# Attention on one core: ScalarE's norms and evictions one tile per head, projections one or two heads later, GpSimd's input roots ahead of the residual

## The diff under test

ScalarE's three norms (input, feed-forward input, after attention) and its residual tiles are issued one 128-row tile at a time at different heads; its copies stand at other heads. TensorE turns the input and projects one head later, makes the values one head later ((0, 7) to (1, 0)) and the second projection two heads later; VectorE's low halves move with them. The high and low halves of the feed-forward input move from the end of a batch to head (0, 1) of the next. GpSimd computes the roots for the input norms ahead of the residual, not behind it. No operand, shape or count of the work changes.

```diff
--- before.py
+++ after.py
@@ -319,10 +319,10 @@
...
                 pool.tensor_tensor(tiles, tiles, u[:], ALU.add).then_inc(x1_ready, 1)
+            if live(2) or live(-2):
+                in_roots(b, live)
             if live(-1):
                 add_residual(b - 1)
-            if live(2) or live(-2):
-                in_roots(b, live)
             if live(-1):
...
@@ -345,11 +345,11 @@
...
 
-        def normalise(dst, src, norm, done):
-
-            for i in range(TB):
-                last = act.activation(dst[:, i, :], src(i), ACT.Identity, bias=shift[:, norm, i:i + 1], scale=rstd[:, norm, i:i + 1])
-            last.then_inc(done, 1)
+        def normalise(dst, src, norm, i, done):
+
+            last = act.activation(dst[:, i, :], src(i), ACT.Identity, bias=shift[:, norm, i:i + 1], scale=rstd[:, norm, i:i + 1])
+            if i == TB - 1:
+                last.then_inc(done, 1)
 
...
@@ -382,14 +382,34 @@
...
 
-        def residual(p):
+        def residual(p, i):
 
...
             wait(act, v_ready, cap(p + 2, B))
-            for i in range(TB):
-                tile = col(p * TB + i)
-                last = act.activation(xres[:, i, :], tile_of(x1, p, i), ACT.Identity, bias=shift_x[:, tile], scale=rstd_x[:, tile])
-            last.then_inc(xres_ready, 1)
+            tile = col(p * TB + i)
+            last = act.activation(xres[:, i, :], tile_of(x1, p, i), ACT.Identity, bias=shift_x[:, tile], scale=rstd_x[:, tile])
+            if i == TB - 1:
+                last.then_inc(xres_ready, 1)
+
+        def rows_in(n, roots_of, i):
+
+            wait(act, in_root_done, ROOT_STEPS * (roots_of - FIRST + 1))
+            wait(act, xT_full, n)
+            normalise(xhat, lambda i: tile_of(x1, n, i), X_IN, i, xhat_ready)
+
+        def rows_ffn(m, roots_of, i):
+
+            wait(act, in_root_done, ROOT_STEPS * (roots_of - FIRST + 1))
+            wait(act, x2T_full, m)
+            wait(act, z_full, cap(2 * m + 5, 2 * B))
+            wait(act, lg_full, m)
+            normalise(xhat2, lambda i: tile_of(x1, m, i), FFN_IN, i, xhat2_ready)
+
+        def rows_after(m, i):
+
+            wait(act, after_root_done, ROOT_STEPS * (m + 1))
+            wait(act, x1_ready, m)
+            normalise(u, lambda i: t[:, i, :], AFTER, i, u_ready)
 
...
@@ -398,42 +418,42 @@
...
                         exp(b, h, j)
+                    if at == (0, 0) and live(-2):
+                        rows_after(p2, 1)
+                    if at == (0, 1) and live(-3):
+                        wait(act, x2T_full, p3 + 1)
+                        act.activation(x2T_hi[:, :, col(p3 * S, S)], turn, ACT.Copy).then_inc(x2T_hi_ready, 1)
                     if at == (0, 2) and live(-1):
                         copy_z(p, 1)
-                    if at == (1, 0) and live(1):
-                        keep_v(n)
                     if at == (0, 3) and live(1):
...
                     if at == (0, 4) and live(-1):
-                        residual(p)
-                    if at == (0, 5) and live(1):
+                        residual(p, 0)
+                    if at == (0, 5) and live(-1):
+                        residual(p, 1)
+                    if at == (0, 7) and live(1):
                         qk_high(n, 0)
...
                         act.activation(lgT, back[:, 0, :], ACT.Copy).then_inc(lgT_ready, 1)
+                    if at == (1, 1) and live(2):
+                        rows_in(n2, b, 0)
                     if at == (1, 2) and live(0):
                         copy_z(b, 0)
-                    if at == (1, 3) and live(1):
+                    if at == (1, 2) and live(1):
+                        keep_v(n)
+                    if at == (1, 3) and live(2):
+                        rows_in(n2, b, 1)
+                    if at == (1, 5) and live(1):
                         qk_high(n, 1)
-                    if at == (1, 4) and live(-2):
-                        wait(act, in_root_done, ROOT_STEPS * (b - FIRST + 1))
-                        wait(act, x2T_full, p2)
-                        wait(act, z_full, cap(2 * b + 1, 2 * B))
-                        wait(act, lg_full, b - 2)
-                        normalise(xhat2, lambda i: tile_of(x1, p2, i), FFN_IN, xhat2_ready)
-                    if at == (1, 6) and live(-1):
-                        wait(act, after_root_done, ROOT_STEPS * b)
-                        wait(act, x1_ready, p)
-                        normalise(u, lambda i: t[:, i, :], AFTER, u_ready)
-                    if at == (1, 5) and live(2):
-                        wait(act, in_root_done, ROOT_STEPS * (b - FIRST + 1))
-                        wait(act, xT_full, n2)
-                        normalise(xhat, lambda i: tile_of(x1, n2, i), X_IN, xhat_ready)
-            if live(-2):
-                wait(act, x2T_full, p2 + 1)
-                act.activation(x2T_hi[:, :, col(p2 * S, S)], turn, ACT.Copy).then_inc(x2T_hi_ready, 1)
+                    if at == (1, 5) and live(-2):
+                        rows_ffn(p2, b, 0)
+                    if at == (1, 6) and live(-2):
+                        rows_ffn(p2, b, 1)
+                    if at == (1, 7) and live(-1):
+                        rows_after(p, 0)
 
...
@@ -517,11 +537,15 @@
...
                         keep_turned(b, h, j)
+                    if (h, j) == (0, 1) and live(-3):
+                        batch = col(p3 * S, S)
+                        wait(dve, x2T_hi_ready, p3 + 1)
+                        dve.tensor_tensor(x2T_lo[:, :, batch], turn, x2T_hi[:, :, batch].bitcast(F32), ALU.subtract).then_inc(x2T_lo_ready, 1)
                     if (h, j) == (0, 3) and live(1):
...
                         norm_z(p, 1)
-                    if (h, j) == (0, 5) and live(1):
+                    if (h, j) == (0, 7) and live(1):
                         qk_low(n, 0)
...
@@ -534,18 +558,14 @@
...
                         statistics(X_IN, lambda i: tile_of(x1, b + 2, i), in_stat_done)
-                    if (h, j) == (1, 1) and live(-1):
+                    if (h, j) == (1, 2) and live(-1):
                         wait(dve, t_ready, p + 1)
...
                         statistics(AFTER, lambda i: t[:, i, :], after_stat_done)
-                    if (h, j) == (1, 3) and live(1):
+                    if (h, j) == (1, 5) and live(1):
                         qk_low(n, 1)
...
                         norm_z(b, 0)
-            if live(-2):
-                batch = col(p2 * S, S)
-                wait(dve, x2T_hi_ready, p2 + 1)
-                dve.tensor_tensor(x2T_lo[:, :, batch], turn, x2T_hi[:, :, batch].bitcast(F32), ALU.subtract).then_inc(x2T_lo_ready, 1)
 
...
@@ -633,18 +653,18 @@
...
 
-                    if (h, j) == (0, 1) and live(1):
+                    if (h, j) == (0, 2) and live(1):
                         wait(pe, xhat_ready, n + 1)
...
                         turn_tiles(xhat, xT_full)
-                    if (h, j) == (0, 4) and live(1):
+                    if (h, j) == (0, 5) and live(1):
                         wait(pe, xT_lo_ready, n + 1)
                         project(n, 0)
-                    if (h, j) == (0, 7) and live(1):
+                    if (h, j) == (1, 0) and live(1):
                         wait(pe, qk_lo_ready, 2 * n + 1)
                         values(n)
-                    if (h, j) == (1, 1) and live(1):
+                    if (h, j) == (1, 3) and live(1):
                         wait(pe, v_raw_ready, n + 1)
...
@@ -672,7 +692,7 @@
...
                         attend(b, 0, 1)
-                    if (h, j) == (1, 5) and live(-2):
+                    if (h, j) == (1, 7) and live(-2):
                         wait(pe, xhat2_ready, p2 + 1)
...
```

## The program it belongs to

```python
x = x + xattn(ctx_1024, layernorm(x))          # x, ctx_1024: (16, 256, 256) f32, 16 heads of 16
x = x + ffn(layernorm(x))                      # 8 experts of 1024, gated by logits over a k-th value

def xattn(encoded, decoded):
    q, k, v = decoded @ Wq.T + bq, encoded @ Wk.T + bk, encoded @ Wv.T + bv     # split in 16 heads
    z = softmax(q @ k.T) @ v
    x = z + decoded
    return layernorm(x) * gamma + beta

def ffn(x):
    logits = einsum('bld,ed->ble', x, gate_weight)
    gates = logits * (logits >= kth_smallest(logits, 6144))
    h = gelu(einsum('bld,ehd->bleh', x, w1) + b1)
    return einsum('blde,ble->bld', einsum('bleh,edh->blde', h, w2) + b2.T, gates)
```

## Where the time went without the edit

| | us |
|---|---|
| median of 3 runs | 1954.05 (1953.09 to 1955.73) |
| the profiled execution | 1952.72 |
| its span on the core | 1950.9 |
| busy: PE, DVE, ACT, POOL | 1849.9, 1149.1, 688.0, 391.0 |
| PE's idle time ahead of the turning of probabilities (L603), ended by ACT's exponential (L360) | 31.3 |
| ACT's idle time from 60 to 440 us, ended by PE's projections: before the high halves (L371), before the values' copy (L376) | 36.9, 22.9 |
| DVE's idle time from 60 to 440 us, ended by PE's turning of probabilities (L603) | 17.9 |
| POOL's idle time from 60 to 440 us before the residual (L301), ended by the load of t | 54.3 |

### Its profile

How to read it: one execution, slowest core, us unless ns; L and a number is a source line. 1 busy time by engine, 2 the same in 40 slices (tenths; PEclk the granted TensorE clock), 3 DMA queues, 4 the chain that set the end, 5 groups by cost and what they waited for, 6 DMA issues and landing times.

```text
span 1950.9 us, 35312 instructions
## 1 busy us (share of the span) xinstructions
PE 1849.9 (95%) x12939; PEld 1649.1 (85%) x12939; DVE 1149.1 (59%) x2280; ACT 688.0 (35%) x1301; POOL 391.0 (20%) x683
## 2 busy tenths in 40 slices
PE   4999999895899999999999999999999999999998
PEld 3777777773788899999999999999999999999997
DVE  4999999994776654544444444444444445444444
ACT  2777777774222222222222222222222222222222
POOL 4456555655000301101100110011011001100000
PEclk9999999997899999999999999999999999999999
DMA  4776666772000200100010001001000100000000
GB/s 87 94 106 100 99 103 95 102 90 63 4 1 1 87 1 0 43 1 1 0 43 1 1 0 44 1 0 43 1 1 0 43 1 1 0 1 12 22 22 33
DMA packets 75863, 65.65 MB, mean 34 GB/s; under 512 B 38138, under 2 KB 67172, under 8 KB 73700
## 3 DMA queue, kind: packets, MB, share of 16 engines
q1 hardware_dynamic: 75748, 64.13, 18.2%
HBM read 30.46 MB, written 8.39 MB: 20 GB/s over the span
## 4 chain that ended last, share of the span: by engine, by line
PE 73%; DVE 1%; ACT 0%; issue 0%; DVEq 0%; ACTq 0%
PE psum L1008 36%; PE psum L995 36%; DVE stage L951 0%; DVE h_hi L897 0%; ACT h_raw L831 0%; PE psum L1035 0%; DVE h_lo L899 0%; PE psum L1055 0%; DVE w_lo L871 0%; ACT w_hi L823 0%; DVE x L907 0%; PE psum L1045 0%; DVE bit L945 0%; DVE tried L947 0%; DVE accept L941 0%
## 5 line engine op out<-in xcount | busy, mean ns | idle before, releaser
L831 ACT ACTIVATE h_raw<-psum,b 128x512 f32<-128x512 f32 x512 | 351.9, 687 | 1084.7 <-PE psum L995 1084.7
L897 DVE CAST h_hi<-h_raw 128x512 fp32r<-128x512 f32 x512 | 224.0, 437 | 691.9 <-ACT h_raw L831 688.5
L1008 PE MATMUL psum<-w_hi,h_hi 128*128 128x256 f32 x2048 | 575.7, 281 | 2.0 <-DVE h_lo L899 2.0
L1008 PE MATMUL psum<-w_hi,h_lo 128*128 128x256 f32 x2048 | 575.0, 281 | 0.0
L1008 PE MATMUL psum<-w_lo,h_hi 128*128 128x256 f32 x2048 | 574.6, 281 | 0.0
L995 PE MATMUL psum<-x2T_hi,w_hi 128*128 (+1 forms) x1024 | 409.1, 399 | 4.9 <-DVE w_lo L871 4.9
L1008 PEld LDWEIGHTS psum<-w_lo,h_hi 128*128 128x128 f32 x2048 | 390.7, 191 | 19.1
L1008 PEld LDWEIGHTS psum<-w_hi,h_hi 128*128 128x128 f32 x2048 | 384.4, 188 | 26.1 <-DVE h_lo L899 3.2
L995 PE MATMUL psum<-x2T_lo,w_hi 128*128 (+1 forms) x1024 | 404.9, 395 | 0.0
L995 PE MATMUL psum<-x2T_hi,w_lo 128*128 (+1 forms) x1024 | 398.7, 389 | 0.0
L1008 PEld LDWEIGHTS psum<-w_hi,h_lo 128*128 128x128 f32 x2048 | 384.4, 188 | 0.0
(11 more groups left out here) (159 smaller groups left out, 1477.7 us busy)
## 6 DMA issues: line engine op xcount, KB each, us to landing
qk_stk<-qk_hi SPq DMA_DIRECT2D x32, 256.0 KB, 4.7
qk_stk<-qk_hi SPq DMA_DIRECT2D x64, 128.0 KB, 5.9
qk_stk<-qk_lo SPq DMA_DIRECT2D x64, 128.0 KB, 6.2
stage<-in_w1T SPq DMA_DIRECT2D x8, 1024.0 KB, 4.8
stage<-in_w2T SPq DMA_DIRECT2D x8, 1024.0 KB, 6.9
x<-in_x SPq DMA_DIRECT2D x16, 256.0 KB, 2.7
ctx_raw<-in_ctxT SPq DMA_DIRECT2D x16, 256.0 KB, 3.7
z_rows<-z SPq DMA_DIRECT2D x32, 128.0 KB, 3.6
```

The costliest lines, as they stand in the source:

```text
L831: act.activation(h_raw[j % 2][:], h_bank[j % HB], ACT.Gelu_apprx_tanh, bias=b1_now[s][:, j:j + 1]).then_inc(gelu_done, 1)
L897: dve.tensor_copy(h_hi[j % HN][:], h_raw[j % 2][:]).then_inc(h_hi_done, 1)
L1008: last = pe.matmul(y_bank[y][:, c, :], a[j % HN][:, tok], m[s][:, j, :], start=(j == 0 and i == 0 and c % 2 == 0), stop=(j == JC - 1 and i ...
```

## Expected

VectorE's 25.1 us of work plus 2.3 us of gaps was taken to set a batch at 27.4 us, 0.8 us more; over 15 batches, 1954 + 12 - 3 (end of stage) = 1963 us, range 1952 to 1972 us.

## Measured

The edit cost 1.5% of the run time.

The changed kernel takes 1984.24 us (1983.26 to 1984.81) against 1954.87 us before (four runs of each): a ratio of 1.0151, 95% interval [1.0133, 1.0169]. That is slower, as forecast, but by 29 us, not by 9. The profiled execution took 1984.73 us, with a span of 1982.9 us.

What follows compares the result with a forecast made beforehand.

Steps and rivals of the forecast that it cites:

- That VectorE nearly fills the batch and sets it: Attention batch: VectorE is busy 28.30 of 30 us, about 25.1 us of work per batch and 1.5 us of gaps.
- The gap at (1, 1): VectorE at head (1, 1): three operations, 1.8 us, cover about 3.8 us of TensorE work and signal, leaving a 2.0 us gap.
- The other gaps close: VectorE in each batch: beyond the forecast gaps of 2.0 and 0.3 us, no waits remain of the earlier 1.5 us.
- the burst of the values: TensorE before turning head (1, 1): values, 1.67 us, then the logits' turn and the attend, 1.32 us.
- 15 batches have this form: Attention stage: 15 batches each take 27.4 us, 0.8 us more than before, so 12 us in all.
- The gap at (1, 4): Head before the next projection: two ScalarE copies stand behind the attend, for an estimated 0.3 us gap.
- ScalarE's spread: Removes TensorE's waits for late exponentials but does not shorten VectorE's list, so at most 1.5 us of gaps per batch goes.
- The end of the stage: GpSimd's roots for the last residual no longer stand behind the input roots, an estimated 2 to 3 us saved.

## Looking back

### Why the prediction was right in its direction and wrong in its size

- **The main cause.** The first projection and the values stand later in TensorE's queue, and a batch of 26.60 us became 28.80 us: VectorE, which was almost full, waits 2.04 us for the turned probabilities of head (1, 1) and 1.03 us for those of head (0, 6), where head (h, j) is head j of half h of a batch. A second chain of nearly the same length runs beside it: ScalarE's input tile at (1, 1) waits 2.01 us for GpSimd's roots and delays the exponentials behind it, and with them the second projection. With the first projection and the values put back alone the kernel took 1981.2 us, with the input tiles moved two heads later alone 1984.4 us, and with both 1954.2 us, the time of before; the changed kernel took 1984.2 us. Each of the two hides the other. Some 6 of the 1981.2 us are four batches in which TensorE's clock fell (told further down).
- **That VectorE nearly fills the batch and sets it: right.** It was busy 28.30 of 30 us before. Its work per batch is unchanged: 28.80 us less the gaps of 2.04, 1.03 and 0.49 us leaves 25.2 us, against the 25.1 us of the forecast.
- **The gap at (1, 1): right.** Forecast was a wait of VectorE of 2.0 us, because TensorE's values now wait for the low half of the first projection, and logits' turn, attend and the turn of (1, 1) stand behind them; it measured 2.04 us. With the two halves made one head earlier it fell to 0.84 us.
- **"The other gaps close": wrong, and the step that failed.** The forecast counted 2.0 us at (1, 1), 0.3 us at (1, 4) and nothing elsewhere. But the same change put the first projection into the head that already has the gate product and the attend. TensorE then takes 3.46 us before it turns the next head, and VectorE has nothing to do for 1.03 us of it. Moving only the gate product one head on cut this gap to 0.32 us and the kernel to 1978.0 us. The forecast weighed the burst of the values and not this one. This term alone is 1.03 of the 1.4 us by which the batch, forecast at 27.4 us, was missed; in the 12 batches that have a gate product it is some 12 of the 20 us by which the time was missed.
- **"15 batches have this form", at 0.8 us more each: wrong for the first ones too.** From its head (1, 1) to that of the next, the first batch took 24.84 us before and 28.17 us after, the second 24.98 and 28.11 us. They have no gate product and less work for VectorE; what makes their waits was not tested.
- **The gap at (1, 4): right in place, 0.49 us and not 0.3 us.** It is also where gains at (1, 1) are given back: it grew to 1.33 us when the halves were made earlier, and TensorE waited 0.91 us for ScalarE's exponential of (1, 3) there. The forecast had two copies of ScalarE in that chain and put 0.3 us on them, but not the input tile, which waits 2.01 us for its roots. In the changed kernel this wait adds nothing to the time, but it is why undoing the visible cause gave little.
- **ScalarE's spread: undersold.** The forecast let it close up to 1.5 us of gaps in a batch. With the old, unspread norms and GpSimd's old order at the new places of the projections the kernel took 2015.6 us, so these two save 31 us there. With all projections put back and the spread kept it took 1956.6 us, so over the kernel before they save nothing on balance. Which of the two parts does it was not separated.
- **The end of the stage: right in sign.** The last residual's roots start 4.11 us after its addition before and 2.21 us after it in the changed kernel, 1.9 us saved where 2 to 3 us were forecast.
- The Trainium skill (TensorE: Matmul & The Clock Gate, section "Architectural detail: the array is 16× 32×32, not 1× 128×128") says that ScalarE's and VectorE's queues are strictly first in, first out. The trace agrees: in the changed kernel the exponential of (1, 2) starts at 257.20 us, behind the input tile that waited until 256.70 us for something it does not use.

### What to carry to other kernels

When one engine is almost full (28.30 of 30 us here), take every long burst of its supplier's queue in turn, count the work that the full engine has left until it needs the item behind the burst, and sum all the shortfalls, not only the largest: here 2.04, 1.03 and 0.49 us in a batch. Moving work later in a queue can lengthen a burst elsewhere, as the projection did beside the gate product and the attend. And an edit that changes nothing alone (1984.4 us, where the changed kernel took 1984.2 us) may be half of the cure (1954.2 us), so test suspected waits together as well as singly.

### What the runs showed of the hardware that was not expected

TensorE's clock fell in the middle of the attention stage when the first projection and the values alone were put back. Its batches have two waits of TensorE for exponentials, 0.93 and 0.90 us, with 1.8 us from the end of one to the end of the other. In four of them the granted clock fell right behind the second wait from full to half, 2.4 to 1.2 GHz, for about 3 us, and the batch took 29.6 us where the others took 28.1. All four executions of this kernel show a mean clock of 0.984 to 0.987, and those of the kernel before that ran beside them 0.988 to 0.990. The windows of one such place (stretch, length, busy of PE, PEld, DVE, ACT, POOL, clock, DMA), and TensorE's timeline:

```profile
254.00:256.00 2.00, 0.89 (x6) 0.69 (x6) 1.55 (x4) 2.00 (x6) 0.74 (x1) 1.00 1.15 118
256.00:257.00 1.00, 0.27 (x2) 0.28 (x3) 1.00 (x4) 1.00 (x3) 0.00 (x0) 0.90 1.15 102
257.00:258.00 1.00, 1.00 (x6) 1.00 (x5) 0.71 (x2) 0.97 (x4) 0.84 (x5) 0.50 1.15 135
```

```profile
256.73 1.09 PE L623 MATMUL psum<-ident,probs 128*128 128x128 f32 x4 [0.90 <-ACT probs L360]
...
258.04 0.41 PE L584 MATMUL psum<-xT_hi,wq_hi 128*128 128x256 f32 x1
258.26 0.41 PE L584 MATMUL psum<-xT_lo,wq_hi 128*128 128x256 f32 x1
```

At half clock the matmuls of 256 columns start 0.21 to 0.22 us apart. The Trainium skill (TensorE: Matmul & The Clock Gate, section "Wait — 56ns, not 53.3ns?") has the columns divided by 1.2 GHz for a cold array, 0.213 us by estimate, and the trace agrees. The other batches of this kernel have the same two waits and kept the full clock; what tells the four apart stays open.

The copies of q and k by DMA have little slack. In the kernel with both edits one batch took 30.13 us, and TensorE waited 2.91 us there for the stacked q and k. Two other batches have such waits, of 2.35 and 1.27 us, and the rest at most 0.23 us; in the kernel before the longest from 60 to 440 us is 0.3 us.
